# Keys and queries on 128 rows in a fused tokenizer, attention and expert kernel, with every engine's order and the dummy products laid anew

## The chip, the cores and the metric

The program runs on all 8 cores of one Trainium2 chip. Each core works alone on its own inputs, and nothing is exchanged. Cores 0 to 3 are on one die, 4 to 7 on the other. The metric is the device time of the slowest core in microseconds (us). A profiled execution gives, for every core, its span from first to last instruction and TensorE's granted clock.

## The reference

Three blocks run after one another on two batches of 640 rows of 64 features:

```python
h = tokenize(x, W)                    # patches of 16 steps, real FFT, linear map to 64 features
h = concatenate([h, txt], axis=1)     # 512 patch rows and 128 text rows
# "a": statistical attention on a layer norm: squared, normalised q and k
h = h + attn(layernorm(h))            # kv = k2^T v over all rows; v + q2 kv / sqrt(N), then W_out
# "b": causal self-attention with rotary positions, 4 heads of 16, 2 key/value heads
u = layernorm(h)
scores = where(causal, q @ k.T / sqrt(16), -1e30); att = softmax(scores); x = u + (att @ v) @ wo.T
# "w": router with softmax over 8 experts, best 2; expert = w2 (silu(w1 f) * (w3 f)), 170 hidden
out = h + x + sum over the best 2 experts of weight * expert(rmsnorm(x))
```

## The kernel before, in words

Four cores share a batch. Each computes the tokenizer, the first attention and the keys of all rows (the kernel holds 9 tiles of 128 rows for a core, in 3 groups of 3), but queries, softmax, router and experts only for the 32 rows of each tile that it owns; with 4 heads that gives 128 query columns a tile. The stages follow one another in letters: `tap`, `tok_*` (tokenizer), `a_*` (first attention), `b_*` (norm, projections, rotary), `max`/`row_max`/`row_split`/`row_turn`/`row_put` (row maxima of the scores), `score`/`exp`/`weigh` (the second product, softmax without division, times values), `w_*` (output projection, router), `early`/`hidden`/`silu`/`gate`/`combine` (experts in 12 chunks), `weight`/`add` (sum).

Keys and queries are stored feature by feature, each as three parts of a split into a high and a low number: KT and QT have 96 such rows (`SLOTS`). Two products use them. `scores_for_max` (lines 998 to 1013) multiplies 96 rows of QT with 96 rows of KT, so that VectorE can find each query's largest score. `score` (line 1030) multiplies the other way round on 98 rows: rows 96 and 97 of KT hold ones, and those of QT hold the negative maximum as two numbers, written by `row_put` (line 521). Both add a causal mask by a product of bf16 tiles (lines 1012 and 1032) in the tiles that need it.

The order of work is written out by hand: the text `ORDER` lists 364 steps as `kind.number`, and `follow` lets each engine take from it, in that order, the steps whose kinds it knows. Thus one list sets the order of all four compute engines; waits on semaphores do the rest. `plan` gives each step that writes to PSUM one of 8 banks from the same list: the bank that was free longest, held until the named reader has come by in the list. `keep.i.n` is a step of TensorE alone: n products of a 128x128 tile of zeros (line 845), whose result nobody reads; the kernel before has 94 of them in 12 places. The DMA queue (SyncE) has an order of its own: tokenizer weights, the two halves of x, `cst`, `small`, the text, expert weights.

The eight parts of the expert weights are scaled on VectorE (`scale`), cast on ScalarE (`high`, line 450), and GpSimd forms the remainder (`low`, line 354). `w_route.0` waits for all eight. GpSimd starts with memsets, among them rows 96 and 97 of KT (line 341).

## Time and profile before

| | |
|---|---|
| runs | 110.36, 108.14, 109.51 us; median 109.51 |
| profiled execution | 109.65 us, slowest span 107.8 us (core 5) |
| spans of cores 0 to 7 | 102.2, 102.3, 106.9, 106.4, 104.2, 107.8, 106.6, 102.6 us |
| mean granted clock | 0.760, 0.757, 0.686, 0.696, 0.738, 0.715, 0.728, 0.746 |
| busy on core 5 | TensorE 99.2 us (92%), its weight loads 80.3, VectorE 55.6, ScalarE 42.3, GpSimd 33.7 |
| chain that ended last | TensorE 69%, DMA 13%, VectorE 8% |

Busy time is a union over an engine's instructions, and TensorE's products are pipelined with modelled ends, so that a product counts as busy for longer than it keeps the next one from starting. The granted clock is a share of 2.4 GHz. In the window view each row gives the stretch, its length, then busy time and number of instructions for TensorE, its weight loads, VectorE, ScalarE and GpSimd, then the granted clock, the share of the DMA engines and GB/s.

### The profile page before, as it was taken

How to read it: one execution, taken by the hardware profiler on the slowest of the kernel's cores; microseconds unless marked ns; L12 is line 12 of the kernel's file. 1: busy time of each engine (PE TensorE's matmuls, PEld its weight loads, DVE VectorE, ACT ScalarE, POOL GpSimd, SP SyncE). 2: the span in 40 equal slices, each digit the busy share in tenths (PEclk: the TensorE clock that was granted, in tenths of full speed). 3: DMA queues.
4: the chain of work that ended last, by engine and by line, in shares of the span. 5: the costliest groups of instructions: out<-in, count | busy, mean ns of one | idle time of the engine just before them, and what ended most of it. 6: DMA issues, size and time to landing. Idle time of an engine off the chain costs nothing.

```text
span 107.8 us, 1931 instructions; the slowest of 8 cores (102.2 to 107.8 us)
## 1 busy us (share of the span) xinstructions
PE 99.2 (92%) x671; PEld 80.3 (74%) x671; DVE 55.6 (52%) x247; ACT 42.3 (39%) x105; POOL 33.7 (31%) x67
## 2 busy tenths in 40 slices
PE   5897999669999999999999999999997999999990
PEld 2185565348788889999999775775675899999980
DVE  0002005499549054866446769150557865599652
ACT  4000011467364133717232353560995374433210
POOL 7600000005333038116322606400383390600840
PEclk9999999985555555555555555556999755589999
...
GB/s 30 239 287 303 298 283 204 203 111 128 0 0 9 0 0 0 0 9 18 0 0 9 3 0 0 18 9 0 0 6 3 0 0 0 0 6 0 0 0 27
DMA packets 2073, 5.95 MB, mean 55 GB/s; under 512 B 1088, under 2 KB 1184, under 8 KB 1680
## 3 DMA queue, kind: packets, MB, share of 16 engines
...
q8 instruction: 5, 0.08, 0.3%
q14 instruction: 4, 0.03, 0.1%
HBM read 5.61 MB, written 0.07 MB: 53 GB/s over the span
## 4 chain that ended last, share of the span: by engine, by line
PE 69%; DMA 13%; DVE 8%; SPq 2%; issue 2%; ACT 2%; POOLq 1%; POOL 1%; DVEq 0%
DMA small<-in_w_small 13%; PE bank L1077 10%; PE bank L845 7%; PE bank L1010 6%; PE bank L1047 5%; PE bank L1120 5%; PE bank L1030 4%; PE bank L970 3%; PE bank L948 3%; PE bank L925 3%; PE bank L914 3%; PE bank L927 3%; DVE XN L627 2%; PE bank L934 2%; PE bank L957 2%; PE bank L877 2%
## 5 line engine op out<-in xcount | busy, mean ns | idle before, releaser
L1077 PE MATMUL bank<-FT,WH 128*114 128x288 f32 (+5 forms) x30 | 11.7, 399 | 0.0
L845 PE MATMUL bank<-zeros 128*128 128x128 bf16 x94 | 10.6, 287 | 0.8 <-DVE G L560 0.8
L1077 PE MATMUL bank<-FT,WL 128*114 128x288 f32 (+5 forms) x30 | 10.9, 376 | 0.0
L718 DVE TENSOR_REDUCE MXC<-bank 128x1 f32<-128x512 f32 (+3 forms) x15 | 7.6, 551 | 4.1 <-PE bank L1010 3.1
L529 ACT ACTIVATE PR<-bank,bias 128x384 f32<-128x384 f32 (+2 forms) x18 | 8.3, 528 | 3.6 <-PE bank L1032 2.8
L550 ACT ACTIVATE SI<-bank,bias 114x288 f32<-114x288 f32 (+1 forms) x12 | 6.0, 502 | 8.8 <-PE bank L1077 8.8
L845 PEld LDWEIGHTS bank<-zeros 128*128 128x128 bf16 x94 | 8.3, 133 | 1.5 <-DVE G L560 0.9
L877 PE MATMUL bank<-X,G 128*64 128x256 f32 x64 | 9.1, 446 | 0.0
L361 POOL TENSOR_TENSOR H<-H,BB 128x192 f32<-128x192 f32 x3 | 1.9, 618 | 20.9 <-DVE BB L607 20.9
L1077 PEld LDWEIGHTS bank<-FT,WH 128*114 128x114 f32 (+1 forms) x30 | 8.2, 273 | 0.0
L1077 PEld LDWEIGHTS bank<-FT,WL 128*114 128x114 f32 (+1 forms) x30 | 8.1, 271 | 0.0
L1010 PE MATMUL bank<-KT,QT 96*128 96x512 f32 (+3 forms) x15 | 7.7, 608 | 0.1
L1120 PE MATMUL bank<-W,HH 114*96 114x64 f32 (+2 forms) x78 | 7.7, 253 | 0.0
L877 PEld LDWEIGHTS bank<-X,G 128*64 128x64 f32 x64 | 5.2, 162 | 3.3 <-issue 1.7
L1047 PE MATMUL bank<-PR,VA 128*32 128x192 f32 (+2 forms) x72 | 7.6, 370 | 0.0
L1120 PEld LDWEIGHTS bank<-W,HH 114*96 114x96 f32 (+1 forms) x78 | 7.5, 164 | 0.0
L354 POOL TENSOR_TENSOR WL<-WR,WH 128x341 fp32r<-128x341 f32 x8 | 7.2, 918 | 0.0
...
L1030 PE MATMUL bank<-QT,KT 98*128 98x384 f32 (+2 forms) x18 | 6.5, 459 | 0.0
L785 DVE TENSOR_TENSOR HH<-SI,bank 114x288 f32<-114x288 f32 (+1 forms) x12 | 5.3, 449 | 2.2 <-ACT SI L550 2.2
L454 ACT ACTIVATE hfm<-bank 128x256 f32<-128x256 f32 x2 | 0.8, 384 | 14.5 <-PE bank L877 14.5
L1047 PEld LDWEIGHTS bank<-PR,VA 128*32 128x32 f32 x72 | 4.4, 132 | 2.4 <-ACT PR L529 0.3
...
## 6 DMA issues: line engine op xcount, KB each, us to landing
...
```

What stands on the lines that cost most here:

```text
L354: po.tensor_tensor(part(WL), part(WR), part(WH), ALU.subtract).then_inc(z["w_split"], 1)
L529: ac.activation(PR[:, u, q0:GW], bank[banks["score", n, j][0]][:, q0:GW], ACT.Exp, bias=b_zero, scale=HD ** -0.5).then_inc(z["e_done"], 1)
L550: ac.activation(SI[0:m, u % SRING, :], bank[banks["early" if u < EARLY else "hidden", u][0]][0:m, 0:OT], ACT.Silu, bias=b_zero[0:m]).then_ ...
L718: ve.tensor_reduce(MXC[:, t, i:i + 1], bank[banks["max", t, i][0]][:, 0:w], AX.X, ALU.max, negate=True).then_inc(z["s_max"], 1)
L785: ve.tensor_tensor(HH[0:m, u, :], SI[0:m, u % SRING, :], bank[banks["early" if u < EARLY else "hidden", u][1]][0:m, 0:OT], ALU.mult).then_ ...
L845: pe.matmul(unread[:, 0:P], zeros[:, 0:P], zeros[:, 0:P], start=True, stop=True)
L877: ins = pe.matmul(dst[C * h:C * h + C, 0:half * NPATCH], G[:, i, :], X[:, b, q, half * h:half * h + half, j:j + NPATCH], start=(i == 0), s ...
L1010: ins = pe.matmul(o[:, 0:w], QT[0:SLOTS, P * t:P * t + P], KT[0:SLOTS, k:k + w], start=True, stop=not last)
L1030: ins = pe.matmul(o[:, q0:GW], KT[:, P * j:P * j + P], QT[:, GW * n + q0:GW * n + GW], start=True, stop=not diag)
L1047: ins = pe.matmul(y[VCOL * kv:VCOL * (kv + 1), q0 // NKV:GW // NKV], VA[:, j, kv, :], weights[:, q0 // P:GT, kv, :], start=(j == 0), stop= ...
L1077: ins = pe.matmul(bank[i][0:m, first:end], w[:, base + c0:base + c0 + m], FT[:, first:end], start=start, stop=not start)
L1120: ins = pe.matmul(dst[0:OG, P * n + lo:P * n + hi], HH[0:m, u, OG * n:OG * n + OG], W2[0:m, u, lo:hi], start=(n == 0 and u % 3 == (e if sp ...
```

## The change

KT and QT get 128 rows. Rows 96 to 127 of KT are set to one (2 rows before), rows 96 to 127 of QT to zero, so that they add nothing until `row_put` writes rows 96 and 97. `scores_for_max` and `score` both use all 128 rows. `row_put.0` and the first product for the maxima wait for the new memset; `score` no longer waits for the memset of KT. `ORDER` is written anew for all engines, with 77 dummy products in 12 places. The waits of each step are the same otherwise, and the DMA queue's order is too. The diff, with the two texts of `ORDER` cut to their first lines:

```diff
--- before.py
+++ after.py
@@ -65,7 +65,7 @@
 WARM = 8
 PVLAG = 2
 SLOTS = 3 * KVW
-KROWS = SLOTS + 2
+KROWS = P
 
 
 S_QK, S_VT = 0, 2 * C
@@ -102,28 +102,28 @@
          "w_out": ["w_x2"], "w_ft": ["w_fT"], "w_route": ["w_top"], "early": ["silu", "gate"], "hidden": ["silu", "gate"]}
 
 ORDER = """
-    keep.0.9 prep_id.0 a_bias.0 prep_qk.0 a_stats.0 prep_ln1.0 a_kr.0 tap.0 tap2.0 tap.1 a_norm.0 a_bias.1 tok_turn.0 wvo.0 tap2.1 keep.1.10 tok_copy.0
-    tok_turn.1 a_turn.0 bb.0 prep_mask.0 a_qk.0 tok_place.0 a_turn.1 a_turn.2 wvo_copy.0 a_stats.1 a_stats.2 a_qk.1 tok_copy.1 a_norm.1 a_rstd.0 scale.0
...
+    tap.0 a_stats.0 prep_qk.0 tap2.0 tok_copy.0 tap.1 tok_turn.0 tap2.1 tok_place.0 wvo.0 tok_turn.1 a_turn.0 prep_mask.0 a_rstd.0 tok_copy.1 a_qk.0
+    keep.0.4 bb.0 a_kr.0 a_norm.0 a_turn.1 wvo_copy.0 cen.0 tok_place.1 prep_id.0 a_qk.1 a_bias.0 prep_ln1.0 a_xT.0 a_turn.2 a_stats.1 a_rstd.1 a_kv.0
...
 """
 
 
@@ -340,6 +340,8 @@
             po.wait_ge(z["c_rows"], 1)
             po.memset(KT[SLOTS:KROWS, :].bitcast(F32), 1.0).then_inc(z["c_rows"], 1)
             po.wait_ge(z["c_rows"], 2)
+            po.memset(QT[SLOTS:KROWS, :].bitcast(F32), 0.0).then_inc(z["c_rows"], 1)
+            po.wait_ge(z["c_rows"], 3)
             po.memset(VA[:, :, :, HD:VCOL], 1.0)
             po.memset(QK2[:, :, :, C:C + 1], 1e-7)
             po.memset(XN[:, :, C:C + 1], 1.0).then_inc(z["c_ones"], 1)
@@ -519,8 +521,10 @@
                               bank[banks["b_turnq", n][0]][0:SLOTS, 0:GW].rearrange("p (h t q) -> p h t q", t=GT, h=NH), ACT.Copy).then_inc(z["b_qT"], 1)
 
             def row_put(n):
+                if n == 0:
+                    ac.wait_ge(z["c_rows"], 3)
                 ac.wait_ge(z["s_mt"], n + 1)
-                ac.activation(QT[SLOTS:KROWS, GW * n:GW * n + GW], bank[banks["row_turn", n][0]][0:2, 0:GW], ACT.Copy).then_inc(z["s_mT"], 1)
+                ac.activation(QT[SLOTS:SLOTS + 2, GW * n:GW * n + GW], bank[banks["row_turn", n][0]][0:2, 0:GW], ACT.Copy).then_inc(z["s_mT"], 1)
 
             def exp(n, j):
                 q0 = max(0, P * (j - GT * n))
@@ -1000,6 +1004,7 @@
                 n = t // GT
                 if t == 0:
                     pe.wait_ge(z["c_bf"], 1)
+                    pe.wait_ge(z["c_rows"], 3)
                 if t % GT == 0 and i == 0:
                     pe.wait_ge(z["b_kT"], n + 1)
                     pe.wait_ge(z["b_qT"], n + 1)
@@ -1007,7 +1012,7 @@
                 last = k + w == (t + 1) * P
                 unit[0] += 1
                 o = take(banks["max", t, i][0], ("s_max", unit[0]))
-                ins = pe.matmul(o[:, 0:w], QT[0:SLOTS, P * t:P * t + P], KT[0:SLOTS, k:k + w], start=True, stop=not last)
+                ins = pe.matmul(o[:, 0:w], QT[:, P * t:P * t + P], KT[:, k:k + w], start=True, stop=not last)
                 if last:
                     ins = pe.matmul(o[:, w - P:w], identb[:, :], maskb[:, 0, :], start=False, stop=True)
                 ins.then_inc(z["s_done"], 1)
@@ -1024,7 +1029,6 @@
                 q0 = max(0, P * (j - GT * n))
                 if j == 0:
                     pe.wait_ge(z["s_mT"], n + 1)
-                    pe.wait_ge(z["c_rows"], 2)
                 o = take(banks["score", n, j][0], ("e_done", step_of(n, j) + 1))
                 diag = j >= GT * n
                 ins = pe.matmul(o[:, q0:GW], KT[:, P * j:P * j + P], QT[:, GW * n + q0:GW * n + GW], start=True, stop=not diag)
```

TensorE's steps of `ORDER` before, without the end:

```
keep.0.9 tap.0 tap2.0 tap.1 tok_turn.0 wvo.0 tap2.1 keep.1.10 tok_turn.1 a_turn.0 bb.0 a_qk.0 a_turn.1 a_turn.2 a_qk.1 cen.0 a_qk.2 a_kv.0 keep.2.12
a_kv.1 a_turnq.0 a_kv.2 keep.3.11 kv_out.0 a_turnq.1 b_mix.0 b_mix.1 a_turnq.2 b_turn.0 keep.4.2 keep.5.2 b_mix.2 b_projk.0 b_rq.0 b_rq.1 b_turn.1
b_projq.0 keep.6.16 b_projk.1 b_turnk.0 b_projq.1 keep.7.9 b_turnq.0 b_turn.2 b_rq.2 max.0.0 max.1.0 b_projk.2 b_turnq.1 b_projq.2 max.2.0 b_turnk.1
b_turnk.2 max.3.0 max.4.0 max.4.1 row_turn.0 b_turnq.2 max.5.0 max.5.1 score.0.0 score.0.1 max.6.0 max.6.1 max.7.0 max.7.1 max.8.0 score.0.2
row_turn.1 weigh.0.0 weigh.0.1 weigh.0.2 score.1.0 max.8.1 max.8.2 score.1.1 score.1.2 score.1.3 score.1.4 score.1.5 weigh.1.0 weigh.1.1 weigh.1.2
weigh.1.3 row_turn.2 w_out.0 score.2.0 score.2.1 score.2.2 score.2.3 score.2.4 score.2.5 weigh.1.4 weigh.1.5 weigh.2.0 weigh.2.1 w_out.1 score.2.6
score.2.7 score.2.8 weigh.2.2 weigh.2.3 weigh.2.4 weigh.2.5 weigh.2.6 weigh.2.7 weigh.2.8 w_ft.0 w_out.2 keep.8.6 w_ft.1 w_route.0 w_route.1 keep.9.9
keep.10.7 early.0 w_ft.2 early.1 hidden.0 early.2 keep.11.1 hidden.1 hidden.2 hidden.3 w_route.2 hidden.4 hidden.5 hidden.6 hidden.7 combine.0
combine.1 hidden.8 combine.2 combine.3 combine.4 hidden.9 hidden.10 combine.5 combine.6 combine.7 combine.8 hidden.11
```

and after:

```
tap.0 tap2.0 tap.1 tok_turn.0 tap2.1 wvo.0 tok_turn.1 a_turn.0 a_qk.0 keep.0.4 bb.0 a_turn.1 cen.0 a_qk.1 a_turn.2 a_kv.0 a_qk.2 keep.1.15 a_kv.1
a_turnq.0 keep.2.7 a_kv.2 keep.3.4 kv_out.0 a_turnq.1 b_mix.0 a_turnq.2 b_mix.1 b_turn.0 b_mix.2 b_rq.0 keep.4.2 b_turn.1 keep.5.7 b_projk.0 b_projq.0
b_turn.2 b_projk.1 b_rq.1 keep.6.9 b_projk.2 b_projq.1 b_turnq.0 keep.7.2 b_turnk.0 b_turnk.1 b_rq.2 max.0.0 keep.8.1 b_projq.2 max.1.0 max.2.0
b_turnq.1 b_turnk.2 keep.9.1 max.3.0 max.4.0 max.4.1 row_turn.0 b_turnq.2 max.5.0 max.5.1 score.0.0 score.0.1 max.6.0 max.6.1 score.0.2 weigh.0.0
weigh.0.1 row_turn.1 max.7.0 max.7.1 score.1.0 score.1.1 max.8.0 score.1.2 max.8.1 score.1.3 score.1.4 score.1.5 max.8.2 weigh.0.2 weigh.1.0 weigh.1.1
weigh.1.2 weigh.1.3 weigh.1.4 weigh.1.5 row_turn.2 w_out.0 score.2.0 score.2.1 score.2.2 score.2.3 score.2.4 score.2.5 score.2.6 score.2.7 w_out.1
score.2.8 weigh.2.0 weigh.2.1 weigh.2.2 weigh.2.3 weigh.2.4 weigh.2.5 weigh.2.6 weigh.2.7 weigh.2.8 w_ft.0 w_out.2 keep.10.19 w_route.0 w_ft.1
w_route.1 early.0 keep.11.6 w_ft.2 early.1 hidden.0 early.2 w_route.2 hidden.1 hidden.2 hidden.3 hidden.4 hidden.5 hidden.6 hidden.7 combine.0
combine.1 combine.2 combine.3 combine.4 hidden.8 hidden.9 combine.5 combine.6 hidden.10 combine.7 combine.8 hidden.11
```

On VectorE, the start was `prep_id.0 prep_qk.0 a_stats.0 prep_ln1.0 a_norm.0 prep_mask.0 wvo_copy.0` and is `a_stats.0 prep_qk.0 prep_mask.0 a_norm.0 wvo_copy.0 prep_id.0 prep_ln1.0`; `scale.6` and `scale.7`, before on either side of `kv_end.0`, now stand around `row_split.2`. On ScalarE, `a_rstd.0` was behind `tok_copy.1` and is ahead of it; `high.5` and `high.6` stand around `y_copy.0 row_put.2`, and `high.7` has moved from behind `exp.2.6` to behind `w_fT.0`, with `low.7` on GpSimd behind it.

## Rows read from the trace of the kernel before

**Rows 1.** the page: granted TensorE clock in 40 slices; costliest groups, ScalarE and GpSimd

```profile
PEclk9999999985555555555555555556999755589999
...
L529 ACT ACTIVATE PR<-bank,bias 128x384 f32<-128x384 f32 (+2 forms) x18 | 8.3, 528 | 3.6 <-PE bank L1032 2.8
...
L361 POOL TENSOR_TENSOR H<-H,BB 128x192 f32<-128x192 f32 x3 | 1.9, 618 | 20.9 <-DVE BB L607 20.9
```

**Rows 2.** spans and mean granted clock of the cores

```profile
core 0: 102.2 us, clock 0.760
...
core 2: 106.9 us, clock 0.686
...
core 5: 107.8 us, clock 0.715
```

**Rows 3.** windows of core 5: stretch, length, busy time, granted clock, DMA

```profile
23.60:60.00 36.40, 35.51 (x212) 31.91 (x212) 21.78 (x100) 16.51 (x45) 12.49 (x28) 0.50 0.04 16
60.00:71.40 11.40, 11.40 (x52) 7.93 (x52) 7.44 (x22) 5.07 (x13) 4.38 (x6) 0.50 0.03 7
...
74.80:85.00 10.20, 9.43 (x96) 6.99 (x95) 6.28 (x29) 7.37 (x21) 4.18 (x6) 1.00 0.01 2
85.00:95.20 10.20, 10.20 (x55) 10.16 (x52) 6.30 (x33) 5.63 (x11) 5.19 (x4) 0.50 0.00 0
```

**Rows 4.** windows of core 4 to its rise, and of core 0

```profile
60.00:67.70 7.70, 7.70 (x37) 5.24 (x39) 6.07 (x15) 3.24 (x8) 3.45 (x4) 0.50 0.00 1
...
81.00:91.00 10.00, 9.54 (x91) 8.97 (x91) 8.34 (x45) 6.05 (x13) 5.20 (x4) 1.00 0.01 2
```

**Rows 5.** windows of core 2, from its rise on

```profile
72.40:84.00 11.60, 11.52 (x96) 8.01 (x94) 5.66 (x27) 8.97 (x23) 4.18 (x6) 0.81 0.01 2
```

**Rows 6.** timeline of core 5, TensorE: start, us, operation [idle before]

```profile
17.67 1.95 PE L877 MATMUL bank<-X,G 128*64 128x256 f32 x16
...
24.32 0.48 PE L905 MATMUL bank<-cst,XN 128*65 128x128 f32 x1 [0.74 <-DVE XN L627]
```

**Rows 7.** timeline of core 6, TensorE, `wvo` and the last taps

```profile
18.05 0.33 PE L850 MATMUL bank<-small 64*65 64x64 f32 x2 [2.37 <-DMA small<-in_w_small]
18.30 3.14 PE L877 MATMUL bank<-X,G 128*64 128x256 f32 x16
```

**Rows 8.** timeline of core 5, VectorE, start of `prep_qk`

```profile
17.39 0.28 DVE L575 TENSOR_REDUCE wmean<-small 65x2 f32<-65x128 f32 x1 [2.78 <-DMA small<-in_w_small]
```

**Rows 9.** timeline of core 5, TensorE, dummies and what follows

```profile
31.98 1.46 PE L845 MATMUL bank<-zeros 128*128 128x128 bf16 x12
33.23 0.43 PE L925 MATMUL bank<-K2R,XN 128*65 128x64 f32 x2
```

**Rows 10.** timeline of core 5, TensorE, products for the maxima and `weigh`

```profile
64.12 1.09 PE L1010 MATMUL bank<-KT,QT 96*128 96x512 f32 x2
...
72.17 2.75 PE L1047 MATMUL bank<-PR,VA 128*32 128x192 f32 x16
```

**Rows 11.** timeline of core 5, ScalarE, first and last exps

```profile
63.94 0.94 ACT L529 ACTIVATE PR<-bank,bias 128x384 f32<-128x384 f32 x2 [0.98 <-PE bank L1032]
...
80.73 0.71 ACT L529 ACTIVATE PR<-bank,bias 128x256 f32<-128x256 f32 x2
```

**Rows 12.** timeline of core 4, ScalarE, first and last exps

```profile
63.19 0.95 ACT L529 ACTIVATE PR<-bank,bias 128x384 f32<-128x384 f32 x2 [0.98 <-PE bank L1032]
...
77.10 0.71 ACT L529 ACTIVATE PR<-bank,bias 128x256 f32<-128x256 f32 x2
```

**Rows 13.** timeline of core 0, ScalarE, last exps

```profile
78.48 0.70 ACT L529 ACTIVATE PR<-bank,bias 128x256 f32<-128x256 f32 x2
```

**Rows 14.** timelines of core 5: GpSimd's memset of KT, VectorE's `scale.0`

```profile
2.70 1.05 POOL L341 MEMSET KT<- 2x1152 f32 x1
...
24.18 0.39 DVE L584 TENSOR_SCALAR WR<-WR 128x341 f32<-128x341 f32 x1
```

**Rows 15.** timeline of core 5, ScalarE, a casting of `high`

```profile
79.82 0.49 ACT L450 ACTIVATE WH<-WR 128x341 fp32r<-128x341 f32 x1
```

More of the change, by code:

```diff
@@ L113 @@
-    b_hT.2 row_max.0.0 max.1.0 row_max.1.0 b_projk.2 b_turnq.1 b_projq.2 b_rqc.2 max.2.0 b_turnk.1 b_turnk.2 a_bias.2 b_ropek.2 row_max.2.0 b_putq.1
-    b_va.2 max.3.0 max.4.0 b_tab.0 b_qs.2 max.4.1 row_turn.0 b_putk.1 row_split.0 b_turnq.2 max.5.0 b_putk.2 max.5.1 row_put.0 row_max.3.0 row_max.4.0
-    b_tab.1 score.0.0 score.0.1 b_ropeq.0 max.6.0 max.6.1 b_putq.2 max.7.0 row_max.4.1 max.7.1 row_max.5.0 exp.0.0 row_max.5.1 max.8.0 exp.0.1 b_tab.2
-    score.0.2 row_split.1 row_turn.1 row_max.6.0 b_ropeq.1 weigh.0.0 own_rs.0 exp.0.2 row_put.1 weigh.0.1 weigh.0.2 score.1.0 max.8.1 max.8.2 y_copy.0
@@ L117 @@
-    row_max.6.1 score.1.1 b_ropeq.2 row_max.7.0 exp.1.0 score.1.2 low.2 row_max.7.1 row_max.8.0 row_max.8.1 score.1.3 exp.1.1 score.1.4 score.1.5
-    weigh.1.0 weigh.1.1 exp.1.2 weigh.1.2 weigh.1.3 row_turn.2 own_d.0 exp.1.3 low.3 row_put.2 exp.1.4 w_out.0 exp.1.5 row_max.8.2 score.2.0 exp.2.0
-    score.2.1 score.2.2 score.2.3 score.2.4 score.2.5 exp.2.1 exp.2.2 weigh.1.4 row_split.2 y_copy.1 weigh.1.5 weigh.2.0 weigh.2.1 exp.2.3 r_init.0
-    exp.2.4 exp.2.5 w_out.1 score.2.6 w_x2.0 score.2.7 w_x2.1 exp.2.6 w_norm.0 score.2.8 w_norm.1 high.7 weigh.2.2 w_rs.0 exp.2.7 weigh.2.3 weigh.2.4
@@ L121 @@
-    weigh.2.5 weigh.2.6 exp.2.8 weigh.2.7 weigh.2.8 w_ft.0 w_out.2 w_x2.2 low.4 keep.8.6 w_ft.1 w_route.0 w_top.0 w_route.1 w_top.1 keep.9.9 w_rs.1
-    keep.10.7 y_copy.2 w_fT.0 early.0 w_fT.1 w_norm.2 w_ft.2 early.1 low.5 w_rs.2 w_fT.2 w_best.0 hidden.0 early.2 keep.11.1 hidden.1 silu.0 gate.0 silu.1
-    silu.2 hidden.2 hidden.3 gate.1 gate.2 w_route.2 hidden.4 silu.3 silu.4 low.6 w_top.2 hidden.5 hidden.6 hidden.7 gate.3 combine.0 combine.1 gate.4
-    silu.5 gate.5 w_best.1 hidden.8 gate.6 r_init.1 combine.2 low.7 silu.6 combine.3 combine.4 silu.7 silu.8 hidden.9 hidden.10 w_best.2 combine.5 w_exp.0
@@ new lines @@
+    b_rr.0 b_hqT.0 b_hl.2 b_turn.2 b_hT.0 b_rqc.0 b_projk.1 b_hT.1 b_rr.1 b_rq.1 b_hqT.1 a_q2.1 a_bias.2 keep.6.9 b_projk.2 b_projq.1 b_turnq.0 b_qs.0
+    a_q2.2 b_rr.2 b_stats.2 b_hT.2 b_ropek.0 b_qs.1 keep.7.2 b_turnk.0 b_rqc.1 b_ropek.1 b_va.0 low.0 b_turnk.1 b_rq.2 b_putq.0 low.1 b_va.1 max.0.0
+    b_putk.0 b_hqT.2 b_ropek.2 keep.8.1 b_rqc.2 b_projq.2 row_max.0.0 max.1.0 b_putk.1 row_max.1.0 max.2.0 b_turnq.1 b_turnk.2 row_max.2.0 keep.9.1
+    max.3.0 b_tab.0 max.4.0 b_va.2 b_qs.2 max.4.1 b_putq.1 row_turn.0 b_turnq.2 b_putk.2 row_split.0 max.5.0 max.5.1 row_max.3.0 score.0.0 row_max.4.0
@@ new lines @@
+    row_max.4.1 row_max.5.0 row_max.5.1 low.2 score.0.1 max.6.0 max.6.1 b_tab.1 score.0.2 weigh.0.0 b_ropeq.0 high.4 b_tab.2 row_put.0 row_split.1
+    weigh.0.1 b_putq.2 exp.0.0 row_turn.1 max.7.0 row_max.6.0 exp.0.1 exp.0.2 row_max.6.1 own_rs.0 b_ropeq.1 row_max.7.0 max.7.1 row_put.1 score.1.0
+    exp.1.0 score.1.1 max.8.0 row_max.7.1 score.1.2 max.8.1 b_ropeq.2 exp.1.1 row_max.8.0 score.1.3 score.1.4 exp.1.2 row_max.8.1 score.1.5 exp.1.3
+    max.8.2 weigh.0.2 row_max.8.2 weigh.1.0 weigh.1.1 scale.6 weigh.1.2 exp.1.4 weigh.1.3 weigh.1.4 low.3 exp.1.5 row_split.2 weigh.1.5 high.5 row_turn.2
@@ new lines @@
+    w_out.0 score.2.0 score.2.1 y_copy.0 row_put.2 high.6 score.2.2 score.2.3 y_copy.1 score.2.4 exp.2.0 score.2.5 exp.2.1 exp.2.2 score.2.6 low.4 own_d.0
+    scale.7 score.2.7 w_out.1 exp.2.3 score.2.8 low.5 weigh.2.0 weigh.2.1 exp.2.4 exp.2.5 w_rs.0 weigh.2.2 w_x2.0 weigh.2.3 weigh.2.4 weigh.2.5 weigh.2.6
+    exp.2.6 w_x2.1 weigh.2.7 w_norm.0 weigh.2.8 exp.2.7 w_ft.0 w_out.2 exp.2.8 w_norm.1 keep.10.19 w_rs.1 w_route.0 y_copy.2 w_x2.2 w_fT.0 w_ft.1 high.7
+    w_fT.1 w_rs.2 w_route.1 early.0 keep.11.6 w_ft.2 w_top.0 w_fT.2 silu.0 early.1 w_norm.2 hidden.0 w_top.1 early.2 w_best.0 w_route.2 gate.0 r_init.0
```

16 lines of the change are left out of this document (8 added, 8 removed).

## The prediction

> **What bounds the kernel now.** I read the page first: TensorE (PE) is the busiest engine by far, and in the 40-slice row its granted clock lies at 5 tenths through the middle of the span [rows 1]. Then the view of the cores: they run the same program, yet spans go from 102.2 to 107.8 us [rows 2]. Then the windows view of the slowest core, core 5, cut where its clock changes [rows 3]: from 23.6 to 74.8 us it has the lower level (0.50, which is 1.2 GHz) while PE is busy 35.51 of 36.40 us and then all the time; it has 2.4 GHz until 85.0 and the lower level again until 95.2. So from 24 to 75 us PE at half speed is the bound. What must be seen is where each core's clock rises: 67.7 us on core 4, 72.4 us on core 2 (and there only to 0.81), 74.8 us on core 5 [rows 3 to 5].
>
> The profiled execution took 109.65 us around its 107.8 us span, 1.85 us more; the median of the three runs is 109.51 us. I predict the slowest core's span and add 1.85.
>
> **What rows have to do with the clock.** A dense PE isn't enough: core 5's PE is busy without a gap from 60.0 to 71.4 us, and stays at 0.50 [rows 3]. That stretch is mostly products for the row maxima, in groups like one of 96 rows by 512 columns; the last thing before the rise is 16 products of `weigh` on all 128 rows, 2.75 us of them [rows 10]. Core 4 has the same order and rises 7 us earlier, so the place at which a core's rise falls also depends on something that isn't in the program. My reading is that full rows count for more than 96 rows. The Trainium skill ("TensorE: Matmul & The Clock Gate", Part 1 on the HAM clock gate) says that the gate opens on how busy TensorE has lately been. By that rule a PE busy 11.40 of 11.40 us needs no more rows, padding would bring nothing, and the sum below would lose its term C and end at 108.0 instead of 104.3. The rows speak against that plain reading, since busy PE stayed at half clock for 50 us [rows 3].
>
> **The change, part by part** (times on core 5 unless said).
>
> A. Start. In the old order `wvo` stands ahead of the second half of the second tap product (`tap2.1`), and `wvo` waits for the weights `small`. On core 6 that is 2.37 us of idle PE, and behind it the taps then run at the lower level for part of their 3.14 us [rows 7]; core 5 needs 1.95 us for them [rows 6]. The new order puts `tap2.1` first. On VectorE (DVE), `prep_qk` waits for the same transfer until 17.39 us with `a_stats.0` behind it [rows 8]; now `a_stats.0` is first, and `a_rstd.0` stands ahead of `tok_copy.1` on ACT. The first `a_turn` could move up by 1.5 us, but the chain of DVE work behind the 17.39 us landing gives the second (24.32 us, [rows 6]) less; my estimate is -1.2, between 0 (the clock falls earlier and eats it) and -1.95 (the last taps, all taken from behind the wait). Core 6 loses 2.37 us of idling and 1.2 us of slower taps there, and core 2 is of its kind: of these 3.6 us I take -2.5. The nine dummies ahead of the taps go; they covered the wait for X. Where a core's clock falls for lack of them, a part of the taps runs slower, 3.14 against 1.95 us for the last part: 1.2 us, most of it beside the wait for `small`. Cost 0 to +1.2, in the bounds.
>
> B. Dummies. 12 of them start within 1.25 us, 0.104 us each, at the lower level [rows 9]. Nothing idles there, so each is paid in full. From the second `a_turn` to the first score product the old order has 52 (12, 11, 2, 2, 16, 9), the new one 48 (15, 7, 4, 2, 7, 9, 2, 1, 1): -0.4 us. They come at other places; if a cover is missing, PE idles for as long as the dummies would have taken, so the cost lies between -0.4 and 0.
>
> C. The padding. No row shows one product with 96 and with 128 rows. The two of tile 6, 96 rows and 896 columns in all, take 1.09 us with the pipeline's end, 0.82 columns a ns [rows 10]; the 128-row dummies pass 128 columns in 0.104 us, 1.23 a ns [rows 9]. So 128 rows aren't slower for a column: cost 0. What they can buy is an earlier rise. The maxima of tiles 5 to 8 and the score products between them are now as full as the `weigh` stretch was. The rise then falls between 0.8 and 4.2 us after the first exp, depending on the core; I take 2.5. What that is worth comes from two cores: core 4 rises 4.5 us after its first exp and needs 14.6 us from the first exp's start to the last one's end (63.19 to 77.81); core 5 rises 10.9 us after it and needs 17.5 us (63.94 to 81.44) [rows 11, 12]. So 6.4 us of later rise cost 2.9 us, 0.45 each. At 2.5 us the stretch is 14.6 - 0.9 = 13.7 us: -3.8 on core 5. It can't be below some 12.3: the 18 exps alone keep ACT busy 8.3 us [rows 1], and two `row_put`, two `y_copy`, three castings `high` and two small activations share the queue. Two of the castings (0.49 us each, [rows 15]) are new in this stretch and stand ahead of `row_put.2` and `y_copy.1`; on DVE `scale.6` (0.39 us, [rows 14]) now delays `row_split.2`, with `row_turn.2`, `row_put.2` and all scores of the last group behind it. The `weigh` products queued on PE cover most of that; without that cover it costs 0.4 to 0.9 us. At an average the stretch lies between 12.3 and 17.5.
>
> D. Tail, from the last exp to the end. Core 0, whose clock doesn't fall again, needs 102.2 - 79.2 = 23.0 us; core 5, with 10.2 us at the lower level, 107.8 - 81.4 = 26.4 us [rows 2, 3, 11, 13]; core 0 has 1.00 at that place [rows 4]. So one such stretch costs 3.4 us. The new order has 19 dummies together after `w_out.2` (22 in three entries before), so it may or may not happen again; over eight cores I keep one such stretch in the sum. `w_route.0` waits for all eight parts of the split weights, and the last (`high.7`, then `low.7` on POOL) now follows `w_fT.0`: the 19 dummies, 1.0 us at full speed, cover that; 0 (0.5 more or less).
>
> E. The rest at nothing. The added memset of 32 rows of QT goes by columns, as the one of KT did: 1.05 us [rows 14]; POOL then stands idle for 20.9 us until `a_bias` [rows 1], so it is hidden. `max.0.0` and `row_put.0` wait for it 50 us later. Old `score` waits for the KT memset are gone, and were long over. No DMA moves on SP's queue; `scale.0` still can't start before the expert weights land, about when it runs now, and as DVE arrives earlier it may wait up to 1 us there, beside PE's own backlog.
>
> Sum for core 5: 107.8 - 1.2 - 0.4 - 3.8 = 102.4. Core 2: 106.9 - 2.5 - 0.4 - 1.6 = 102.4, where 1.6 is a rise 4.2 us earlier at (1 - 0.50/0.81) each. Both give 102.4, and 104.3 us as time. Without a low stretch in core 5's tail, core 2 still sets it.
>
> **Rivals.**
> 1. Rows don't count, as by busy time alone. Core 5 keeps its late rise: 107.8 - 1.2 - 0.4 = 106.2, a time of 108.0. For it: in core 5's tail the clock lies low under work of 128 rows too [rows 3]. Against: the 50 us of busy PE at half clock.
> 2. The rise comes earlier, but the start gives nothing back (the clock falls sooner without the front dummies, and PE is bound by its own work from there): 102.4 + 1.2 + 0.7 for longer taps = 104.3 of span on core 5 and 104.9 on core 2, a time near 106.7.
> 3. Slower: at full clock PE runs ahead of ACT in the exp stretch, idles, and loses the clock there. It decides once the clock stays low through the exp stretch and most of the tail: +2.9 or more in the stretch (what parts cores 4 and 5) and two more low stretches of 3.4 us in the tail: 104.3 + 2.9 + 6.8 = 114.0. For it: PE will wait for ACT more, and core 5 lost the clock right behind this stretch [rows 3]. Against: core 0 keeps it there [rows 4].
>
> **Numbers.** Forecast 0.60, rival 1 0.18, rival 2 0.14, rival 3 0.08. The likeliest is 104.3 us. Its own bounds: about 101.5 (the front gives all it can, no low stretch, ACT's 12.3 us) and 107.5. The range reaches up to rival 1: 101.5 to 108.3. The measurement tells 2% apart, so faster means under 107.3 us and slower over 111.7. The forecast gives 0.58 to faster, rival 2 0.12, rival 1 0.03: 0.73. Slower: rival 3, 0.07. The rest, 0.20, is within.
>
> **What would show it.** A: no wait for `small` between the transposes of the first tap half and the last taps, and the second `a_turn` near 23 us. B: b_mix and first score product some 1 to 1.6 us earlier on every core. C: the granted clock rising within 4.2 us of the first exp on all cores; a rise as late as before with 128-row products says rival 1. D: windows of the tail with 0.50 in them. A clock row that falls to 5 between the first exp and the last says rival 3. The prediction is wrong if PE shows idle gaps in the stretch at half clock, which had none.

## The result

The changed kernel took 101.45 us, the median of 4 runs (101.25 to 102.14). The kernel before, run beside it, took 109.3 us (108.14 to 110.36, 4 runs). The ratio is 0.929, with a 95% interval of 0.9225 to 0.9357: 7.1% faster. The profiled execution took 102.14 us around its slowest span of 100.3 us, 1.84 us more, as in the kernel before. Like the prediction's forecast it is faster by more than 2%; it lies 2.85 us below the forecast of 104.3, and 0.05 us below the lower end of the range (101.5 to 108.3). Executions in which one die lagged behind the other at a lower clock are left out of the ratios given with an interval, while the medians of the experiments keep them.

The page of the profile after, taken on core 1, which is now the slowest:

```profile
span 100.3 us, 1897 instructions; the slowest of 8 cores (97.9 to 100.3 us)
...
PE 90.6 (90%) x654; PEld 73.5 (73%) x654; DVE 56.3 (56%) x247; ACT 42.0 (42%) x105; POOL 34.9 (35%) x68
...
PEclk9999999997555555555555555559999999999996
...
PE 48%; DMA 16%; DVE 14%; ACT 10%; issue 3%; POOL 3%; SPq 2%; POOLq 1%; DVEq 0%
```

The clock row is to be held against the one in [rows 1]. It still falls to 5 tenths at a quarter of the span, but now it rises earlier, and the second stretch of fives in the tail is gone. The last line gives the shares of the chain of work that ended last. The spans and mean clocks of the cores answer [rows 2]:

```profile
core 0: 97.9 us, clock 0.773
core 1: 100.3 us, clock 0.771
...
core 5: 99.2 us, clock 0.752
```

All eight lie between 97.9 and 100.3 us; before they lay between 102.2 and 107.8. Core 5 was the slowest and lost 8.6 us, core 0, the fastest, 4.3, and core 1 the least, 2.0. So only a part of the gain is common to all cores, and the rest is that the cores now lie closer together.

Where core 5's 8.6 us went can be added up, since its trace is there on both sides. Its windows after (stretch, length, busy time and count for TensorE, weight loads, VectorE, ScalarE, GpSimd, then clock, DMA share, GB/s), which answer [rows 3]:

```profile
60.00:67.00 7.00, 7.00 (x33) 4.69 (x32) 4.59 (x14) 3.25 (x8) 2.04 (x2) 0.50 0.00 1
67.00:76.90 9.90, 9.90 (x101) 7.48 (x99) 6.53 (x29) 9.07 (x24) 2.73 (x5) 1.00 0.04 8
76.90:86.00 9.10, 8.46 (x80) 7.55 (x79) 7.07 (x36) 6.02 (x16) 5.42 (x5) 1.00 0.01 2
86.00:97.00 11.00, 9.90 (x100) 9.76 (x98) 8.72 (x41) 2.97 (x6) 4.24 (x7) 1.00 0.01 1
```

The clock rises at 67.0 us instead of 74.8 and stays at 1.00. The same core's timelines of TensorE (start, duration, operation, idle time before it) and ScalarE's exps:

```profile
16.52 1.95 PE L881 MATMUL bank<-X,G 128*64 128x256 f32 x16
18.39 0.33 PE L854 MATMUL bank<-small 64*65 64x64 f32 x2
...
22.58 0.90 PE L909 MATMUL bank<-cst,XN 128*65 128x128 f32 x3 [0.33 <-DVE XN L631]
...
62.30 1.10 PE L1015 MATMUL bank<-KT,QT 128*128 128x512 f32 x2
```

```profile
62.12 0.95 ACT L533 ACTIVATE PR<-bank,bias 128x384 f32<-128x384 f32 x2 [0.72 <-PE bank L1036]
...
75.34 1.17 ACT L533 ACTIVATE PR<-bank,bias 128x384 f32<-128x384 f32 x3
```

- The second `a_turn` (products of `cst` and `XN`) starts at 22.58 instead of 24.32 us [rows 6]: -1.7. The last taps now run ahead of `wvo` and start 1.15 us earlier.
- From there to the first exp (62.12) it is 39.5 us; before it was 39.6 (24.32 to 63.94) [rows 6, 11]: -0.1.
- From the first exp to the last one's end (76.5) it is 14.4 us; before it was 17.5 [rows 11]: -3.1.
- From there to the end it is 22.7 us (99.2 - 76.5); before it was 26.4 [rows 2, 11]: -3.7.

Together -8.6 us.

### The profile page after: what moved, and what is told of

Read it like the earlier page. It is cut to its first block, busy times and chain, and to the rows that moved or that the text cites. A ratio compares the mean times of both kernels' runs of the same rounds, so it can differ in the third digit from the quotient of the medians.

```text
span 100.3 us, 1897 instructions; the slowest of 8 cores (97.9 to 100.3 us)
## 1 busy us (share of the span) xinstructions
PE 90.6 (90%) x654; PEld 73.5 (73%) x654; DVE 56.3 (56%) x247; ACT 42.0 (42%) x105; POOL 34.9 (35%) x68
## 4 chain that ended last, share of the span: by engine, by line
PE 48%; DMA 16%; DVE 14%; ACT 10%; issue 3%; POOL 3%; SPq 2%; POOLq 1%; DVEq 0%
DMA small<-in_w_small 16%; PE bank L849 7%; PE bank L1015 4%; ACT PR L533 4%; PE bank L974 4%; PE bank L952 4%; PE bank L918 3%; PE bank L929 3%; PE bank L1051 3%; POOL R L428 3%; PE bank L931 3%; PE bank L938 2%; PE bank L1034 2%; PE bank L961 2%; PE bank L909 2%
## 5 line engine op out<-in xcount | busy, mean ns | idle before, releaser
L849 PE MATMUL bank<-zeros 128*128 128x128 bf16 x77 | 9.1, 278 | 0.0
L1081 PE MATMUL bank<-FT,WH 128*114 128x288 f32 (+5 forms) x30 | 8.1, 302 | 0.1
L1081 PE MATMUL bank<-FT,WL 128*114 128x288 f32 (+5 forms) x30 | 7.6, 281 | 0.0
L615 DVE BATCH_NORM_STATS2 BN<-H 128x6 f32<-128x64 f32 x18 | 2.8, 210 | 8.3 <-ACT H L460 8.3
L1015 PE MATMUL bank<-KT,QT 128*128 128x512 f32 (+3 forms) x15 | 7.4, 560 | 0.0
L849 PEld LDWEIGHTS bank<-zeros 128*128 128x128 bf16 x77 | 6.8, 128 | 0.4
L1051 PE MATMUL bank<-PR,VA 128*32 128x192 f32 (+2 forms) x72 | 6.0, 320 | 0.0
L456 ACT ACTIVATE hfm<-bank 128x256 f32<-128x256 f32 x2 | 0.8, 384 | 12.3 <-PE bank L881 12.3
L1081 PEld LDWEIGHTS bank<-FT,WH 128*114 128x114 f32 (+1 forms) x30 | 5.3, 177 | 0.4 <-DVE HH L789 0.3
L1034 PE MATMUL bank<-QT,KT 128*128 128x384 f32 (+2 forms) x18 | 5.5, 397 | 0.0
L428 POOL TENSOR_TENSOR R<-R,YW 96x192 f32<-96x192 f32 x6 | 3.5, 589 | 5.4 <-DVE YW L797 4.9
```

Of the source, the lines that this page charges most:

```text
L428: po.tensor_tensor(R[:, :, :], R[:, :, :], YW[:, v, :, e, :], ALU.add).then_inc(z["m_tr"], 1)
L849: pe.matmul(unread[:, 0:P], zeros[:, 0:P], zeros[:, 0:P], start=True, stop=True)
L1015: ins = pe.matmul(o[:, 0:w], QT[:, P * t:P * t + P], KT[:, k:k + w], start=True, stop=not last)
L1034: ins = pe.matmul(o[:, q0:GW], KT[:, P * j:P * j + P], QT[:, GW * n + q0:GW * n + GW], start=True, stop=not diag)
L1051: ins = pe.matmul(y[VCOL * kv:VCOL * (kv + 1), q0 // NKV:GW // NKV], VA[:, j, kv, :], weights[:, q0 // P:GT, kv, :], start=(j == 0), stop= ...
L1081: ins = pe.matmul(bank[i][0:m, first:end], w[:, base + c0:base + c0 + m], FT[:, first:end], start=start, stop=not start)
```

## The experiments

All percentages and medians below are of timed executions; the clocks and rows are of one profiled execution of each kernel. The kernel before, run again beside the four groups in which the kernels ran, took 110.29 (experiments 1 to 3), 109.35 (4, 5, and lean), 108.2 (6 and before_nofront) and 108.53 us (7). Its single executions spread widely (104.9 to 111.4 us in all four groups), those of the kernel after did not. The kernel after was not run again in these groups, so differences from its 101.45 us are between groups, and those of about 1 us are uncertain.

**1. Which half of the change brings the gain: the padding or the order.** Two kernels, each with one half. (`order_only` keeps the added wait of `row_put.0`.)

```
pad_only:    ORDER of the kernel before; KROWS = P, memset of QT[96:128], products on 128 rows
order_only:  ORDER of the kernel after;  KROWS = SLOTS + 2, products on 96 and 98 rows
```

> The kernel before with the padding alone: KT and QT on 128 rows in both products, the memset of QT and its waits, and the old ORDER with its 94 dummy products. The instruction stream and the columns are the same as before, only the rows differ. Theory (full rows count for the clock): the granted clock rises 1 to 4.5 us after the first exp on every core instead of 4.3 to 10.9 us, the stretch of exps takes 13.5 to 14.5 us, and the time is 105 to 107 us against 109.3. Rival (busy time alone counts): the rise comes where it did, 67.7 to 74.8 us, and the time stays within 1% of 109.3 us.

> The changed kernel without the padding: the new ORDER and its 77 dummies, with 96 rows in the products for the maxima and 98 in the score products, as in the kernel before. Theory (rows count): the start and the tail stay as in the changed kernel, but the clock rises 4 us or more after the first exp and the stretch of exps takes 15 to 17 us instead of 13 to 14: 103.5 to 106 us of time against 101.45. Rival (the new order does it all): 101 to 102 us, and the rise 2 to 5 us after the first exp as in the changed kernel.

The padding alone took 107.69 us (106.13 to 108.72), the order alone 103.89 us (102.94 to 104.54). Against 101.45 us with both, the padding is worth 2.4 us on top of the new order, and no execution of the one lies within the range of the other. On top of the old order the medians differ by 2.6 us (110.29 and 107.69), but the four executions with the padding lie inside the range of the seven without it (104.9 to 110.97), so a gain in time isn't shown there; the median also missed the 105 to 107 us that was expected. The clock shows the effect in both orders. In the profiled executions it rises, counted from the first exp and as a mean over eight cores, 6.5 us after it in the kernel before, 3.1 with the padding alone, 5.3 with the order alone, and 3.3 with both. The latest of the eight is 10.9, 4.6, 9.5 and 4.9 us. So the padding takes 1.9 to 3.3 us off the mean and more off the latest, and what the slowest core does is what the metric sees. The other profiled kernels agree: `before_nofront` (experiment 4), with the old order and 96 rows, rises 4.6 to 7.4 us after the first exp, and no core of a padded kernel that rises there does so later than 4.9 us. Core 4 of the order alone is such a late one, and core 0 of the padding alone shows what the padding does not cure (windows, columns as above):

```profile
62.00:71.40 9.40, 9.40 (x48) 6.43 (x49) 5.86 (x19) 5.64 (x14) 3.20 (x3) 0.50 0.05 10
71.40:78.00 6.60, 6.60 (x67) 4.96 (x65) 3.62 (x19) 5.16 (x13) 1.57 (x3) 1.00 0.00 0
```

```profile
63.20:68.30 5.10, 5.10 (x24) 3.18 (x25) 4.50 (x12) 2.27 (x6) 2.67 (x3) 0.50 0.00 0
81.90:92.20 10.30, 10.30 (x57) 10.26 (x54) 6.38 (x33) 5.63 (x11) 5.20 (x4) 0.50 0.00 0
```

Core 4 with 96 rows is busy for all of 9.40 us from its first exp (61.9 us) on and gets the clock at their end; core 0 with 128 rows has its first exp at 64.0 and the clock at 68.3. But with the old order the low stretch in the tail stays, on cores 0, 2 and 3, and cores 6 and 7 have 0.81. With the new order no core has either in these profiled executions, whether padded or not. So the padding brings the rise forward, the rest comes with the order, and the order is the larger part.

**2. Is the order of `tap2.1` and `wvo` what the start gains?**

```diff
-    ... tok_turn.0 tap2.1 tok_place.0 wvo.0 tok_turn.1 ...
+    ... tok_turn.0 wvo.0 tap2.1 tok_place.0 tok_turn.1 ...
```

> The changed kernel with wvo.0 again ahead of tap2.1 on TensorE, as in the kernel before; nothing else moves. Theory (step A of the prediction: PE stood behind the wait for `small`): the last taps start only after `small` has landed, the first b_mix comes 1 to 2 us later and the time is 102.5 to 103.5 us. Rival (VectorE's chain behind the same landing sets that place): within 0.3 us of 101.45.

Measured 102.56 us (101.72 to 103.76), 1.1 us more than the kernel after, with ranges that overlap. The wait for `small` is back on some cores, as on core 1:

```profile
18.27 0.33 PE L854 MATMUL bank<-small 64*65 64x64 f32 x2 [1.03 <-DMA small<-in_w_small]
18.53 1.95 PE L881 MATMUL bank<-X,G 128*64 128x256 f32 x16
```

But the expected delay of 1 to 2 us doesn't reach the first `b_mix`: the mean of the seven cores that lose the clock is 39.15 us in the profiled execution, against 39.09 over the eight cores of the kernel after. That is what the rival said. Over all executions the cores that lose the clock have a mean span of 99.3 us against 98.9. So what the swap is worth lies between the 0.1 us of this trace and the 1.1 us of the medians, against 1.9 us by which the new order moves the first `b_mix` (40.9 to 39.1 as a mean); which of the other moves at the start brings the rest was not tried. The surprise is in the view of the cores:

```profile
core 6: 97.6 us, clock 0.773
core 7: 83.7 us, clock 1.000
```

Core 7 runs the same program and ends 13.9 us or more before the others: its clock stays at 1.00 from 12.9 us to the end, and its first exp is at 48.6 us where the others have theirs at 61.4 to 63.7. In five executions seven of forty cores ended by 86.3 us, and the others at 97.6 us or later; in the kernel after none of 48 did. Nothing in my prediction had asked why the clock falls at 23 us at all; experiments 5 and 6 do.

**3. What do the 48 dummies in the low stretch do?**

```diff
-    keep.1.15  keep.2.7  keep.3.4  keep.4.2  keep.5.7  keep.6.9  keep.7.2  keep.8.1  keep.9.1
```

> The changed kernel without the nine entries of dummies between the third a_qk and max.4 (keep.1 to keep.9, 48 products); keep.0, keep.10 and keep.11 stay. It computes the same. If each dummy at half clock is paid in full, as step B of the prediction took it, the time falls by 48 x 0.104 = 5.0 us, to 96.5 us, as long as the clock rises at the same place of the program. Rival: they stand where TensorE would have to wait for the other engines anyway, and the time stays at 101 to 102 us; a mix gives 98 to 100. If they hold a part of the clock's rise, it comes later after the first exp than 1.8 to 4.9 us.

Measured 96.94 us (96.56 to 96.97): 4.5 us faster than the kernel after. At 0.104 us each [rows 9] the 48 come to 5.0 us, so nine tenths of it was paid. Spans lie between 93.5 and 95.2 us, and the clock rises a mean of 3.7 us after the first exp against 3.3. These dummies do not hold the clock, which is low there already, and bring it back at most 0.4 us sooner.

**4. What ended the tail's low stretch and the 0.81?** The new order differs there in many places; two of them can be undone by themselves.

```diff
 tail_thin
-    exp.2.8 w_norm.1 keep.10.19 w_rs.1
+    exp.2.8 w_norm.1 keep.10.1 w_rs.1
 front_dummies
-    tap.0 a_stats.0 prep_qk.0
+    keep.12.9 tap.0 a_stats.0 prep_qk.0
```

> The kernel after with one dummy product instead of 19 in the group that follows the last attention weights (the group that fills the wait for the last routing values). Theory 1: these 19 keep TensorE's clock at 1.0 over the tail, which the kernel before lost on cores 4, 5 and 6 for 10.2 us each. Then some cores show a stretch at 0.5 between the last exp and the end, and the time goes up by 1 to 5 us over the kernel after, to 102.5 to 106. Theory 2: the group only fills time in which TensorE waits anyway, and the clock holds by the real products: no low stretch, and the time stays within 0.6 us of 101.45 or falls by up to 1.0.

> The kernel after with 9 dummy products put back ahead of everything else, as the kernel before had them behind its warm-up (its first group keep.0.9). Theory 1: the stretch at 0.81 on cores 2 and 3 of the kernel before came of that early load: one or two cores of a die show 0.81 again, from about 13 us on, and their time is 2 to 4 us longer. Theory 2: the 0.81 has another cause: all cores stay at 1.0 and 0.5, the dummies lie in the wait for the first transfers, and the time is 101.0 to 102.2.

Without 18 of the 19 dummies it took 104.64 us (104.52 to 104.89), 3.2 us more, and four of eight cores lose the clock in the tail. Core 1, from the last exp on:

```profile
76.10:80.50 4.40, 3.20 (x34) 2.44 (x31) 2.76 (x14) 2.44 (x10) 1.36 (x2) 1.00 0.01 4
80.50:90.70 10.20, 10.15 (x52) 9.88 (x49) 6.88 (x35) 5.54 (x10) 4.74 (x4) 0.50 0.00 0
```

TensorE works for 3.20 of 4.40 us there and then has 10.2 us at the lower level for real work. The longest wait is `w_route.0`'s for GpSimd's last part of the split weights, as step D named it:

```profile
77.86 0.23 PE L849 MATMUL bank<-zeros 128*128 128x128 bf16 x1
78.77 0.25 PE L1074 MATMUL bank<-WH,FT 128*96 128x8 f32 x1 [0.67 <-POOL WL L356]
```

In the kernel after the 19 dummies stand in just that wait: `w_route.0` starts 1.04 us after the first of them (core 1, below), against 0.91 us after the single one here. They cost 0.13 us.

```profile
79.06 1.23 PE L849 MATMUL bank<-zeros 128*128 128x128 bf16 x19
80.10 0.23 PE L1074 MATMUL bank<-WH,FT 128*96 128x8 f32 x1
```

The kernel before had 22 dummies in three smaller groups around the same place, and lost the clock on three cores. In the 4 us behind the last exp TensorE is busy for 3.48 us in the kernel after and 3.23 us in the kernel before (on the cores without 0.81), and for 2.80 us here. Within one kernel these sums are the same on cores that lose the clock and cores that keep it, so they go with how many cores fall and do not tell which. Another kernel with both edits, without the 48 dummies and with one instead of 19 (`lean`), repeats it:

> The kernel after without the dummy groups of the low-clock stretch (keep.1 to keep.9, 48 dummies) and with one dummy instead of 19 in the group behind the last weights. By the theory that the 19 hold the clock in the tail: 98 to 101, with a low stretch in the tail on some cores. By the theory that they do nothing: 96.0 to 97.0, as with the 19.

It took 100.43 us (100.36 to 100.54), 3.5 us more than with the 19, and six of eight cores lose the clock in the tail. So dummies are worth 3.2 to 3.5 us in one place and -4.5 in another.

With nine dummies ahead of the taps it took 103.92 us (101.47 to 105.69), and in the profiled execution the third level is back, on two cores of one die. Core 2 (windows):

```profile
13.60:20.80 7.20, 6.13 (x43) 3.28 (x40) 4.15 (x27) 2.33 (x7) 0.00 (x0) 0.81 1.00 232
...
65.10:76.30 11.20, 11.20 (x90) 8.46 (x90) 6.79 (x27) 8.93 (x23) 4.55 (x6) 0.81 0.04 8
```

From 13.6 us on, 0.81 stands where the other cores have 1.00. That is one execution's clock. Five of the six times lie between 103.6 and 105.7 us, but the sixth is 101.47 us, the kernel after's time. The mirror image doesn't hold:

```diff
 before_nofront
-    keep.0.9 prep_id.0 a_bias.0
+    prep_id.0 a_bias.0
```

> The kernel before without the 9 dummy products ahead of the first taps (keep.0). In front_dummies those 9, put into the kernel after, brought 0.81 to cores 2 and 3 and 104 us. If they are what calls the 0.81, no core of this kernel shows it (8 of 8 at 1.0 and 0.5 in the profile), and since the low stretches in the tail stay, the time is 105 to 108.5 against 109.3. If the 0.81 comes from another part of the order too, some cores show it still and the time is the kernel before's within 0.6 us.

Its profiled execution has only 1.0 and 0.5 on all eight cores and took 107.12 us, as expected; but the other three took 110.5 to 112.9 us, with single cores at 109 to 111 us of span, and the median is 110.66 us against 108.2. What these cores had is in no trace. So 0.81 came with the nine dummies in the one profiled execution that has them in the new order. That they cause it isn't shown: one of six executions went without a loss of time, and `hold3` (experiment 7), with 30 dummies in the same place, shows no 0.81.

**5. Can the clock be kept from falling at 23 us?** TensorE waits in many short places between 19 and 45 us. `hold` puts dummies there:

```diff
-    ... wvo.0 tok_turn.1 a_turn.0 prep_mask.0 ...
+    ... wvo.0 tok_turn.1 keep.12.20 a_turn.0 keep.13.14 prep_mask.0 ...
+    bb.0 keep.14.9   keep.3.4 -> keep.3.9   kv_out.0 keep.15.7   b_turn.0 keep.17.5
```

> The kernel after with 65 more dummy products in the places between 19 and 45 us where TensorE waits for other engines (20 behind the second token transpose, 14 behind the first attention transpose, 9 behind the bias row, 5 more in keep.3, 7 behind the key-value output, 5 behind the first transpose of the second block, 5 elsewhere). In the run wvo_first one core of eight kept its clock at 1.0 from 12.9 us to the end and finished at 83.7 us where the others took 98 to 100. Theory 1: the clock falls at 19 to 24 us because TensorE idles there: with the places filled it stays at 1.0 on all cores, the span falls to 83 to 87 us and the time to 85 to 89. Theory 2: it falls whatever fills the waits, on all or most cores; then each dummy in the low stretch adds about 0.107 us where nothing covers it, and the time is 102 to 107. Between them: some cores hold and some do not; the time is then that of the slowest, as in theory 2.

(The kernel holds 60 dummies more, not 65.) The six times were 91.62 to 102.06 us, median 101.23. Neither theory holds for all cores; the cores do:

```profile
core 0: 83.3 us, clock 0.969
core 1: 99.6 us, clock 0.777
...
core 3: 89.8 us, clock 0.903
```

Five of eight held their clock and ended by 83.3 us. Over the six executions 23 of 48 cores ended by 84.2 us. The time is that of the slowest, as the last sentence of the expectation said. The useful rows are those up to the fall on core 1, beside the same piece of program on core 0:

```profile
25.00:28.90 3.90, 3.78 (x30) 3.05 (x29) 3.73 (x16) 3.12 (x8) 1.17 (x3) 1.00 0.21 89
28.90:66.50 37.60, 37.39 (x232) 32.62 (x231) 22.50 (x92) 14.93 (x40) 14.97 (x31) 0.50 0.01 3
```

```profile
23.80:27.80 4.00, 3.88 (x30) 3.21 (x30) 3.83 (x16) 3.25 (x9) 1.34 (x3) 1.00 0.30 123
27.80:81.40 53.60, 50.79 (x508) 43.98 (x507) 43.04 (x196) 32.95 (x84) 28.67 (x47) 1.00 0.02 5
```

Both are busy for all but 0.12 us, and one loses the clock. (The next expectation names a wait of 0.9 us here; the rows show only these 0.12 us, on cores 3 and 6 as well.) What is in this piece are small products. On core 1's timeline of TensorE:

```profile
26.81 0.28 PE L929 MATMUL bank<-K2R,XN 128*65 128x64 f32 x2
27.02 0.28 PE L931 MATMUL bank<-st,QK 128*64 128x1 f32 x2
```

Two products over one column are shown busy for as long as two over 64, and they start about 0.1 us apart, while 30 dummies over 128 columns take 1.85 us at full clock (core 0 of `hold3`, experiment 7), 0.06 us each. So the busy row counts such work in full although few columns pass. Whether the clock does is not shown by this; what the piece needs can be tried, by filling it.

**6. The same piece filled.** `hold2` adds 6 dummies behind the second `a_qk` and 10 ahead of the first `a_kv`, and lengthens seven later groups by 26.

```diff
-    a_qk.1 a_bias.0 ... a_stats.1 a_rstd.1 a_kv.0
+    a_qk.1 keep.18.6 a_bias.0 ... a_stats.1 a_rstd.1 keep.19.10 a_kv.0
+    keep.1.17 keep.4.4 keep.6.12 keep.7.7 keep.8.4 keep.9.8 keep.11.10
```

> The kernel of the run hold with 41 dummy products more: 6 behind the second query-key product, 10 ahead of the first key-value product, and 25 spread over nine later groups. In hold five of eight cores kept their clock from 13 us to the end and ran 83 us; on the other three it fell at 28.0 to 28.9 us, in a stretch in which the products are small and TensorE waits for 0.9 us ahead of the key-value product. Theory 1 (what TensorE does between 24 and 29 us decides): all eight cores hold in most executions, spans 83 to 86, time 85 to 88. Theory 2 (a core falls by chance or by what its neighbours draw, whatever its own TensorE does): some cores fall as before, time 91 to 103.

(42 dummies more, in truth.) It took 87.97 us (87.71 to 88.44), and the ratio to the kernel before is 0.818 (0.8075 to 0.8278). All eight cores hold, in all four executions (32 of 32, after 23 of 48 in `hold`): spans 83.6 to 86.6 us. The page and core 0's windows:

```profile
PE 76.6 (89%) x756; PEld 62.7 (73%) x756; DVE 53.7 (62%) x247; ACT 41.6 (48%) x105; POOL 34.8 (40%) x68
...
PEclk9999555899999999999999999999999999999999
...
PE 62%; ACT 13%; DMA 10%; DVE 4%; POOL 3%; issue 3%; SPq 1%; POOLq 1%; DVEq 0%; ACTq 0%
```

```profile
29.60:50.70 21.10, 20.51 (x237) 18.66 (x235) 17.33 (x83) 12.19 (x33) 13.57 (x30) 1.00 0.02 5
50.70:63.30 12.60, 12.56 (x113) 9.29 (x115) 9.67 (x40) 11.15 (x29) 5.27 (x7) 1.00 0.04 8
63.30:86.30 23.00, 19.13 (x194) 18.04 (x190) 16.23 (x76) 9.67 (x24) 9.63 (x11) 1.00 0.02 5
```

There are 102 products more than in the kernel after (756 and 654) and TensorE is busy 14.0 us less. The tail, from the last exp's end on, takes 22.7 us as on every core of the kernel after. The stretch of exps takes 12.3 us from the first start to the last end, with ScalarE busy 11.15 of 12.60 us. The gain is the long low stretch: the first exp comes at 48.6 to 51.3 us instead of 61.3 to 63.3.

**7. Does the padding still do something where the clock holds, and can the taps be had at full clock too?**

```
hold2_96:  hold2 with products on 96 and 98 rows
hold3:     hold2 with keep.20.30 ahead of tap.0
```

> The kernel of the run hold2 without the padding: the score products contract 96 and 98 rows as in the kernel before. By the theory that the padding acts only through the time at which a low clock rises, it has nothing to do where the clock holds: no core falls, spans 83.5 to 86.5, time within 0.4 us of hold2's 87.97. By the rival that the 128 rows also keep a high clock from falling in the score products, some cores fall between 45 and 60 us and the time is 90 to 96.

> The kernel of the run hold2 with 30 dummy products ahead of the first taps, where TensorE waited 3.2 us for the first input and six cores ran the taps at 0.5 (8.1 us on core 0 from 10.1 to 18.2). Theory 1: the clock holds through the taps too, which then take 5.4 to 6 us, and the time is 85 to 86.5. Theory 2, from front_dummies (9 dummies there, 0.81 on cores 2 and 3): this load ahead of the taps brings 0.81 on the cores of a die, and the time is 88.5 to 93.

`hold2_96` took 87.40 us (87.17 to 87.51) with all cores at full clock from 15.1 us on at the latest. The padding isn't needed there, and 87.40 us is the best of all kernels here, 0.57 us below `hold2` and 14 us below the kernel after (ratio to the kernel before 0.818, 0.8153 to 0.8212). Core 1, twelve microseconds from its first exp:

```profile
49.70:61.70 12.00, 12.00 (x111) 8.85 (x112) 9.31 (x38) 10.62 (x27) 5.18 (x7) 1.00 0.03 8
```

That is the work of the padded kernel in the same time. The padded kernel loses 0.3 us just ahead of the first `score` (4.3 us from the first product for the maxima to it, against 4.0). Core 0's `row_put.0` and first `score`, in `hold2` and then in `hold2_96`:

```profile
50.21 0.48 ACT L527 ACTIVATE QT<-bank 2x384 fp32r<-2x384 f32 x1 [0.89 <-PE bank L1024]
50.74 0.44 PE L1034 MATMUL bank<-QT,KT 128*128 128x384 f32 x1
```

```profile
48.80 0.48 ACT L523 ACTIVATE QT<-bank 2x384 fp32r<-2x384 f32 x1 [0.52 <-PE bank L1020]
49.38 0.42 PE L1030 MATMUL bank<-QT,KT 98*128 98x384 f32 x1
```

`score` waits for `row_put.0`, which starts 0.40 us after the end of the last `row_turn` product in the padded kernel and 0.04 us after it in the other, on all eight cores. This doesn't come from the rows: `order_only`, with 96 rows, has the 0.40 us too. What these kernels share is the second wait ahead of `row_put.0`, for the memset that ended 45 us earlier; `hold2_96` and the kernel before don't have it, and both show 0.04. With the old order (`pad_only`) the same wait costs less, 0.10 us. In the kernel after `score` starts 0.4 us after `row_put.0` has ended, so there the delay is hidden.

`hold3` took 88.37 us (88.08 to 88.84), 0.4 us more than `hold2`. The time is close to the second theory's (0.1 us below its 88.5), but the mechanism isn't: no core of the profiled execution shows 0.81. The cores part at the start instead, as the timelines of TensorE on cores 0 and 1 show:

```profile
7.05 1.85 PE L849 MATMUL bank<-zeros 128*128 128x128 bf16 x30 [0.80 <-DVE G L564]
9.51 5.53 PE L881 MATMUL bank<-X,G 128*64 128x256 f32 x48 [0.61 <-DMA X<-in_x]
```

```profile
8.81 3.38 PE L849 MATMUL bank<-zeros 128*128 128x128 bf16 x30 [0.79 <-DVE G L564]
12.12 6.22 PE L881 MATMUL bank<-X,G 128*64 128x256 f32 x48
```

On core 0 the 30 dummies fit into the wait for X. On core 1 they start 1.8 us later and take 3.38 us instead of 1.85, so the taps start 2.6 us late. Core 0's span is 83.1 us and core 1's 87.0. The mean over the cores gets better (84.9 us against 85.6 in `hold2`), the slowest core doesn't.

## Why the prediction was right, and where it was not

**That rows count (the reading of the clock, term C).** Right. Rival 1, that the busy share alone counts, is out: pad_only keeps the stream, its order and its columns and rises 3.3 us earlier as a mean. The rows cost nothing per column: the pair of tile 6, 896 columns, takes 1.10 us on 128 rows and took 1.09 on 96 [rows 10]. The prediction had this from dummies in bf16, another type than the products', so its row did not show it; the run does. The term was -3.8 for core 5, and its stretch of exps gave -3.1 (14.4 us, where 13.7 were forecast). The assumed rise, 2.5 us after the first exp and at most 4.2, was somewhat early: 1.8 to 4.9 us in the kernel after, with core 5 at 4.9 and cores 1 and 3 at 4.7 and 4.3. For the slowest core a value from the upper half should have been taken. The Trainium skill ("TensorE: Matmul & The Clock Gate", Part 1 on the HAM clock gate) says that the gate follows how busy TensorE has lately been. By the profile's busy row that would have predicted no gain from padding and no fall on core 1 of `hold` at 3.78 of 3.90 us busy. The measurements decide: the busy row of the profile doesn't tell what the clock does here.

**A, the start.** Right in sign and somewhat too small: -1.2 was forecast for core 5, the second `a_turn` came 1.7 us earlier; -2.5 for cores 2 and 6, whose first `b_mix` came 2.6 and 3.1 us earlier. The mechanism, TensorE standing behind the wait for `small`, is not borne out as the cause: with the swap undone the first `b_mix` comes 0.1 us later as a mean, where the new order as a whole brought 1.9 us (40.9 to 39.1). Rival 2, that the start gives nothing back, is out: without the front dummies the last taps took 1.95 us on every core, and the first `score` comes 2.1 us earlier as a mean.

**B, the dummies.** -0.4 was forecast; the stretch they stand in, from the second `a_turn` to the first exp, gave -0.1 on core 5, inside the bounds. But the step asked the small question. It took 52 against 48 and found 0.4 us; that the 48 left are paid too, 5.0 us by the same row, was not asked (4.5 us measured).

**C's neighbours.** What the castings and `scale.6` moved into the stretch of exps cost can't be told apart. ScalarE set a floor that I put at 12.3 us; with the clock held it is 12.3.

**D, the tail and the 0.81.** This is the step that was mis-sized, and it makes up the miss of 2.85 us. The sum kept one low stretch of 3.4 us in the tail of the slowest core and 0.81 on core 2. The profiled execution has neither on any core. The reason for keeping them was "it may or may not happen again". The clock goes behind a gap after the last attention weights, and 19 dummies in one group fill it; tail_thin shows 3.2 us for them. With D at zero the sum for core 5 is 107.8 - 1.2 - 0.4 - 3.8 - 3.4 = 99.0, and its span was 99.2; for a time of 100.8 against 101.45. The slowest core, 1, has 1.1 us more than core 5, all from a later start. For the 0.81 the cause stays open: order_only has none, and it stood again on two cores with nine dummies ahead of the taps, but neither `before_nofront` nor `hold3` bears them out as the cause.

**Rival 3, the clock lost in the stretch of exps,** is out: no core of the kernel after falls there. With the clock at full level all through, TensorE is busy for 12.56 of 12.60 us of it (`hold2`). The place to lose the clock is the wait behind this stretch, which tail_thin lays open.

**E, the rest at nothing.** Right in the kernel after, though the added wait of `row_put.0` costs 0.3 us once the clock is held (experiment 7).

So the sign and the mechanism of the padding were right, and the split of the gain was not. On core 5 I gave the padding 3.8 us and the order 1.6; measured in time, each on top of the other, the padding has 2.4 and the order 6.2 (pad_only to the kernel after). That the time came out within 3 us of the forecast is in part luck: the padding was put too high and the order far too low.
